# The last head of a graph-attention kernel in two halves of its rows, and the verdict's maxima beside it

### Which function is being tuned?

```python
# x: (8, 2048, 256) f32, adj: (8, 2048, 2048) int32 of 0 and 1; 4 heads of 64
h = jnp.maximum(_layernorm(x), 0.0)
x = x + gnn(h, adj, W, a_src, a_dst, bias, ln_gamma, ln_beta)

def gnn(nodes, adj, ...):
    h = jnp.einsum('bnd,hde->bhne', nodes, W)
    ...                                        # weight = leaky_relu(e_src + e_dst) where adj is an edge
    attention = jax.nn.softmax(weight, axis=-1)
    dst = jnp.einsum('bhij,bhje->bhie', attention, h) + bias
    out = jax.nn.relu(dst) + h
    mu, var = out.mean(-1), out.var(-1)        # over the 64 numbers of a head
    return (out - mu) / jnp.sqrt(var + 1e-6) * ln_gamma + ln_beta
```

### Which lines change?

The last head (n = 31) is finished in two halves of 8 tiles each. Head 30 is finished first, then the first half's front (`last_half(0)`), then the evacuation of the last but one pass, the first half's variance, the byte maximum, the first half's finish (`last_sum(0)`), and then the last pass and the second half. Each half's rows are stored by a DMA of their own. GpSimd's two reductions over the partitions move from `verdict_block` to the end of GpSimd's part of `edges_block`, where they wait for the byte maximum; the three small tiles and two semaphores that they need are declared ahead of it. The diff, without signatures and declarations:

```diff
@@ -847,6 +851,14 @@
                         pool.wait_ge(centred, done(n - 1))
                     cast_unit(nc, pool, adj_rows, edge_dram, edge_cast, n + CASTS_AHEAD,
                               (n + CASTS_AHEAD) % 2)
+
+                pool.wait_ge(byte_done, 1)
+                nc.gpsimd.partition_all_reduce(most[:].rearrange("p a h -> p (a h)"),
+                                               extremes[:].rearrange("p a h -> p (a h)"), P,
+                                               bass.bass_isa.ReduceOp.max)
+                nc.gpsimd.partition_all_reduce(top_byte[:], byte[:], P, bass.bass_isa.ReduceOp.max
+                                               ).then_inc(reduced, 1)
+                pool.wait_ge(reduced, 1)
 
             @block.sync
             def _(sp):
@@ -916,8 +928,12 @@
                         head_window(b, h, False)
                 for h in range(HEADS):
                     head_window(batches - 1, h, True)
-                store_y(batches - 1)
-                sp.wait_ge(y_stored, 16 * (START + batches))
+                for m in (0, 1):
+                    rows = slice(batches * span - (2 - m) * span // 2, batches * span - (1 - m) * span // 2)
+                    sp.wait_ge(y_done, done(heads - 1 + m))
+                    sp.dma_start(in_pairs(out_rows[rows, :]),
+                                 tile_pairs(y[:, m * half_tiles:(m + 1) * half_tiles, :])).then_inc(y_stored, 16)
+                sp.wait_ge(y_stored, 16 * (START + batches + 1))
 
             @block.scalar
             def _(act):
@@ -992,9 +1008,22 @@
                 for h in range(HEADS):
                     head_window(batches - 1, h, True)
                 head_deviation(heads - 2)
+                def last_square(m):
+                    some = slice(m * half_tiles, (m + 1) * half_tiles)
+                    act.wait_ge(centred, done(heads - 1 + m))
+                    nc.scalar.activation(scaled[:, some, :], o[:, some, :], ACT.Square).then_inc(squared, 1)
+
+                def last_deviation(m):
+                    some = slice(m * half_tiles, (m + 1) * half_tiles)
+                    act.wait_ge(var_done, done(heads - 1 + m))
+                    nc.scalar.activation(stat[:, 2, some], stat[:, 1, some], ACT.Sqrt, bias=eps[:, 1:2],
+                                         scale=1.0 / HEAD_DIM).then_inc(dev_done, 1)
+
+                last_square(0)
                 copy_v(passes - 1, slots - 1)
-                square(heads - 1)
-                head_deviation(heads - 1)
+                last_deviation(0)
+                last_square(1)
+                last_deviation(1)
 
             @block.tensor
             def _(pe):
@@ -1207,45 +1236,89 @@
                         for u in range(slots):
                             turn(b, h, u)
                 n = heads - 1
-                evacuate(passes - 2, batches - 1, slots - 2, HEADS - 1)
+
+                def last_half(m):
+
+                    some = slice(m * half_tiles, (m + 1) * half_tiles)
+                    h = HEADS - 1
+                    dve.wait_ge(folded, done(passes - 1 - (1 - m) * slots // 2))
+                    nc.vector.reciprocal(rden[:, some], num[:, some, HEAD_DIM]).then_inc(rden_done, 1)
+                    dve.wait_ge(rden_done, done(n + m))
+                    dve.wait_ge(scale_done, done(n - 1))
+                    nc.vector.tensor_tensor(o[:, some, :], num[:, some, 0:HEAD_DIM], over(rden[:])[:, some, :],
+                                            ALU.mult).then_inc(weighted, 1)
+                    dve.wait_ge(weighted, done(n + m))
+                    nc.vector.tensor_tensor(o[:, some, :], o[:, some, :], row_of_head(bias_b, h)[:, some, :],
+                                            ALU.add).then_inc(biased, 1)
+                    dve.wait_ge(biased, done(n + m))
+                    nc.vector.scalar_tensor_tensor(
+                        out=o[:, some, :], in0=o[:, some, :], scalar=0.0,
+                        in1=h_own[:, some, h * AUG:h * AUG + HEAD_DIM], op0=ALU.max, op1=ALU.add
+                        ).then_inc(h_used, 1)
+                    dve.wait_ge(h_used, done(n + m))
+                    nc.vector.tensor_reduce(stat[:, 0, some], o[:, some, :], axis=AX.X, op=ALU.add
+                                            ).then_inc(summed, 1)
+                    dve.wait_ge(summed, done(n + m))
+                    nc.vector.scalar_tensor_tensor(
+                        out=o[:, some, :], in0=over(stat[:, 0, :])[:, some, :], scalar=1.0 / HEAD_DIM,
+                        in1=o[:, some, :], op0=ALU.mult, op1=ALU.subtract).then_inc(centred, 1)
+
+                def last_variance(m):
+                    some = slice(m * half_tiles, (m + 1) * half_tiles)
+                    dve.wait_ge(squared, done(n + m))
+                    nc.vector.tensor_reduce(stat[:, 1, some], scaled[:, some, :], axis=AX.X, op=ALU.add
+                                            ).then_inc(var_done, 1)
+
+                def last_sum(m):
+
+                    some = slice(m * half_tiles, (m + 1) * half_tiles)
+                    cols = y[:, some, (HEADS - 1) * HEAD_DIM:HEADS * HEAD_DIM]
+                    dve.wait_ge(dev_done, done(n + m))
+                    nc.vector.reciprocal(stat[:, 3, some], stat[:, 2, some]).then_inc(rstd_done, 1)
+                    dve.wait_ge(rstd_done, done(n + m))
+                    nc.vector.scalar_tensor_tensor(out=scaled[:, some, :], in0=o[:, some, :], scalar=-1.0,
+                                                   in1=over(stat[:, 3, :])[:, some, :], op0=ALU.mult,
+                                                   op1=ALU.mult).then_inc(scale_done, 1)
+                    dve.wait_ge(scale_done, done(n + m))
+                    nc.vector.tensor_tensor(scaled[:, some, :], scaled[:, some, :],
+                                            row_of_head(gamma_b, HEADS - 1)[:, some, :], ALU.mult
+                                            ).then_inc(gamma_done, 1)
+                    dve.wait_ge(gamma_done, done(n + m))
+                    nc.vector.tensor_tensor(cols, cols, scaled[:, some, :], ALU.add).then_inc(y_added, 1)
+                    dve.wait_ge(y_added, done(n + m))
+                    nc.vector.tensor_tensor(cols, cols, row_of_head(beta_b, HEADS - 1)[:, some, :], ALU.add
+                                            ).then_inc(y_done, 1)
+
                 invert_deviation(n - 1)
                 scale(n - 1)
+                times_gamma(n - 1, batches - 1, HEADS - 2)
+                add_to_y(n - 1, batches - 1, HEADS - 2)
+                add_beta(n - 1, HEADS - 2)
+                last_half(0)
+                evacuate(passes - 2, batches - 1, slots - 2, HEADS - 1)
                 fold(passes - 2, n, slots - 2)
-                times_gamma(n - 1, batches - 1, HEADS - 2)
+                last_variance(0)
+                dve.wait_ge(checked, done(passes - 1))
+                nc.vector.tensor_reduce(byte[:], any_edge[:].bitcast(U8), axis=AX.XY, op=ALU.max
+                                        ).then_inc(byte_done, 1)
+                last_sum(0)
                 evacuate(passes - 1, batches - 1, slots - 1, HEADS - 1)
                 fold(passes - 1, n, slots - 1)
-                invert_sums(n)
-                add_to_y(n - 1, batches - 1, HEADS - 2)
-                weigh(n)
-                add_beta(n - 1, HEADS - 2)
-                add_bias(n, HEADS - 1)
-                relu_add_h(n, batches - 1, HEADS - 1)
-                head_sum(n)
-                centre(n)
-                variance(n)
-                invert_deviation(n)
-                scale(n)
-                times_gamma(n, batches - 1, HEADS - 1)
-                add_to_y(n, batches - 1, HEADS - 1)
-                add_beta(n, HEADS - 1)
-
-
-def verdict_block(nc, sb, ps, sem, extremes, any_edge, verdict, column):
+                last_half(1)
+                last_variance(1)
+                last_sum(1)
+
+
+def verdict_block(nc, sb, ps, sem, top_byte, most, verdict, column):
 
     with ExitStack() as s:
-        byte = sb(s, "byte", [P, 1], F32)
-        top_byte = sb(s, "top_byte", [P, 1], F32)
-        most = sb(s, "most", [P, 3, HEADS], F32)
         good = sb(s, "good", [P, 5, HEADS], F32)
         all_good = sb(s, "all_good", [P, 1], F32)
-        summed, reduced, step = sem(s, "summed"), sem(s, "reduced"), sem(s, "verdict_step")
+        step = sem(s, "verdict_step")
         with nc.Block() as block:
 
             @block.vector
             def _(dve):
-                nc.vector.tensor_reduce(byte[:], any_edge[:].bitcast(U8), axis=AX.XY, op=ALU.max
-                                        ).then_inc(summed, 1)
-                dve.wait_ge(reduced, 1)
                 nc.vector.tensor_scalar(good[:, 0, :], column[:], MAX_COLUMN, None, ALU.is_le)
                 for n, bound in ((1, MAX_DST), (2, MAX_SRC)):
                     nc.vector.tensor_scalar(good[:, n, :], most[:, n, :], bound, None, ALU.is_le)
```

(19 more changed lines are left out.)

### What does the profiler show before the change?

The page is one execution under the profiler, slowest core; times in us unless marked ns, Lnnn a source line. Parts: engine busy times, 40 slices in busy tenths (PEclk is TensorE's granted clock), DMA queues, the critical chain, the costliest instruction groups (busy, mean ns, idle before and its releaser), DMA issues. The chain is left out here.

```text
span 1648.8 us, 43766 instructions
## 1 busy us (share of the span) xinstructions
PE 1353.1 (82%) x17840; PEld 1195.2 (72%) x17840; DVE 1502.2 (91%) x2548; ACT 1292.9 (78%) x1201; POOL 164.5 (10%) x118
## 2 busy tenths in 40 slices
PE   5988898239988998889799979887989799889980
PEld 3544455139887888888798879886988788888880
DVE  4888899658998999899989998998999899999994
ACT  3878788389987888788878978886988698888800
POOL 0455455400000000000000000000000000000000
PEclk9999999669999999899999989998999899999995
DMA  6999885981495669565956595668567765834101
GB/s 144 243 291 274 282 282 186 318 263 53 85 161 140 149 139 158 143 148 129 181 147 174 119 173 131 180 107 152 130 180 129 130 162 149 155 120 148 46 2 52
DMA packets 215627, 261.99 MB, mean 159 GB/s; under 512 B 147144, under 2 KB 147536, under 8 KB 204880
## 3 DMA queue, kind: packets, MB, share of 16 engines
q1 hardware_dynamic: 212880, 225.62, 44.9%
q0 software_dynamic: 2560, 33.56, 19.6%
HBM read 253.12 MB, written 106.70 MB: 218 GB/s over the span
## 5 line engine op out<-in xcount | busy, mean ns | idle before, releaser
L1014 PE MATMUL m_ps<-uv,mask 128*128 128x130 f16 x8192 | 1026.2, 226 | 87.5 <-DVE other L1056 86.1
L1016 PE MATMUL m_ps<-uv,other 128*128 128x130 f16 x8192 | 1025.7, 227 | 2.2 <-issue 2.2
L939 ACT ACTIVATE bits<-s_row,neg_now 128x2048 int8<-128x2048 f32 x504 | 973.4, 1995 | 7.9 <-DMA s_row<-score_cols 4.4
L1014 PEld LDWEIGHTS m_ps<-uv,mask 128*128 128x128 fp8e4 x8192 | 830.2, 102 | 120.5 <-issue 120.5
L1016 PEld LDWEIGHTS m_ps<-uv,other 128*128 128x128 fp8e4 x8192 | 824.7, 101 | 1.7 <-issue 1.7
L1050 DVE TENSOR_TENSOR mask<-bits,at 128x1024 int32<-128x1024 int32 x256 | 310.8, 1215 | 15.0 <-PE m_ps L1016 9.3
L1056 DVE TENSOR_TENSOR other<-mask,at 128x1024 int32<-128x1024 int32 x256 | 311.0, 1216 | 0.0
L534 PE MATMUL h_ps<-wx,normed_t 128*128 128x296 f32 x512 | 150.2, 439 | 31.5 <-DVE score L626 31.5
L1008 PE MATMUL m_ps<-lone,eps_row 1*128 1x260 f16 x512 | 80.9, 278 | 115.0 <-DMA lone<-h_sum 50.6
L1073 DVE SCALAR_TENSOR_TENSOR parts<-m_ps,rho_now,v_part 128x130 f32<-128x130 f32 x512 | 144.2, 343 | 33.0 <-ACT v_part L948 33.0
L367 POOL TENSOR_TENSOR tables<-whole,tables 128x1040 f16<-128x1040 f32 x64 | 144.6, 2261 | 145.6 <-ACT tables L492 145.6
(11 more groups left out here) (82 smaller groups left out, 840.9 us busy)
## 6 DMA issues: line engine op xcount, KB each, us to landing
uv_rows<-tables SPq DMA_DIRECT2D x32, 1040.0 KB, 8.6
uv<-uv_rows SPq DMA_DIRECT2D x32, 1040.0 KB
edge_pairs<-adj_dram POOLq DMA_DIRECT2D x32, 1024.0 KB, 13.7
s_row<-score_cols SPq DMA_DIRECT2D x32, 1024.0 KB, 7.3
h_rows<-haug SPq DMA_DIRECT2D x8, 2080.0 KB
h_own<-h_rows SPq DMA_DIRECT2D x8, 2080.0 KB, 18.2
xt<-x_dram SPq DMA_DIRECT2D x8, 2048.0 KB, 9.9
y<-x_dram SPq DMA_DIRECT2D x8, 2048.0 KB, 19.1
```

The source lines that it names most:

```text
L939: one = nc.scalar.activation(of_node(bits[q][:].bitcast(I8), j), s_row[q][:], ACT.Sign, scale=-1.0, bias=neg_now[q][:, j:j + 1])
L1014: nc.tensor.matmul(sums[:, it, 0:COLS], tile_of(mask[u % 2], j, it), uv[q][:, j, 0:COLS], start=False, stop=False)
L1016: last = nc.tensor.matmul(sums[:, it, COLS:2 * COLS], tile_of(other[u % 2], j, it), uv[q][:, j, COLS:2 * COLS], start=False, stop=j == til ...
```

### How fast was the old version?

| | |
|---|---|
| time, median of 3 | 1654.58 us (1653.26 to 1656.38) |
| profiled execution, its own time | 1650.53 us |
| its span in the trace | 1648.8 us |
| busy share, VectorE / TensorE / ScalarE / GpSimd | 91% / 82% / 78% / 10% |
| 1603.0 to 1610.0 us | VectorE busy 4.06 us, TensorE 6.31 us |
| 1610.0 to 1628.2 us | VectorE busy 16.31 us, TensorE none |
| 1628.2 to 1636.0 us | no engine busy, DMA engines 75% |
| 1636.0 to 1643.5 us | VectorE busy 3.06 us, GpSimd 0.80 us |
| 1643.5 to 1648.8 us | no engine busy |

### What happened to the run time?

The edit saved 0.61% of the run time.

| | before | after |
|---|---|---|
| time, first comparison, 4 runs each | 1653.92 us (1653.12 to 1656.38) | 1643.98 us (1643.97 to 1645.09) |
| ratio, 95% interval | | 0.9939 (0.9922 to 0.9956) |
| time, second comparison, 22 and 7 runs | 1653.11 us (1650.05 to 1656.05) | 1645.57 us (1641.87 to 1649.11) |
| ratio, 95% interval | | 0.9958 (0.9942 to 0.9973) |
| span of the profiled execution | 1648.8 us | 1642.1 us |

The kernel is faster, by 9.9 us in the first comparison and by 7.5 us in the second. The profiled executions differ by 6.7 us, but the one of after came 1.4 us later to the end of the program. From the start of the last `any_edge` operation, which both kernels do in the same place just ahead of the part that differs, the end is 8.1 us shorter.

The account below looks back on a forecast made before the run. The prediction took one chain behind the last pass's last matmul (VectorE, store, byte maximum, GpSimd, verdict) to set the end: -6.5 +2.2 -2.8 = -7.1 us, so 1654.6 becomes about 1647.5 us, with 8 chances in 10 for 1645.0 to 1650.8.

Parts of the forecast that it names:

- the saving at the store: Output store at the end: first MB hidden behind VectorE's work, the second taking about 4.6 us, saving some 2.8 us.
- the stretch behind the verdict: From the verdict to the program's end: assumed to stay at 5.3 us.
- byte maximum to verdict's first operation: End of the program: byte maximum and GpSimd's reduction move inside the last head's work, so 6.5 us go.
- VectorE's last operation ends: Last head on VectorE: half-size operations, charged 0.71 us each, make it finish at 1630.3, 2.2 us later than before.
- The strongest way to a slower kernel: Last head on VectorE: twenty half-size operations at 1.22 us add 10.8 us, giving 1658 us; slower by over 0.2%: 0.03.

### Why the prediction missed

The kernel was forecast at 1647.5 us with a range from 1645.0 to 1650.8, 7.1 us faster; the first comparison measured 1643.98 us, below the range. The direction and the mechanism were right. What failed is the sizes and the range: the saving at the store was put at 2.8 us and measured 3.2, the stretch behind the verdict was taken to stay and lost 0.5 us, and the range left too little room for how much whole executions spread. Of the 3.5 us between forecast and measurement, 1.0 lies in the end of the program, 0.7 in the starting point (1654.6 us, where the comparison measured 1653.9), and 1.8 are the part of the 9.9 us that the end of the program does not show.

Main cause: the verdict's preparation left the path. Before, 6.5 us passed from the start of the byte maximum, which stood behind the last store, to the verdict's first operation. With the byte maximum and the two GpSimd reductions moved alone, the end of the program (from the last check of the adjacency to the end of the span) was 6.5 us shorter (41.0 us against 47.5) and the median 7.5 us (ratio 0.9959, 0.9946 to 0.9972), as much as the whole change gave beside it (7.5 us, 0.9958). What the two halves add to that, 1.5 us, is seen in the ends of the traces (39.5 against 41.0 us) and not in these medians. Most of these 6.5 us is GpSimd's start-up: with the byte maximum alone moved early nothing was won (47.4 against 47.5 us of end), and with one reduction alone moved early, byte maximum to verdict fell from 6.49 to 2.80 us (one run and one trace of each). Before, the first reduction started 5.7 us behind GpSimd's two configuration instructions, which stood at the start of the verdict's block; the byte maximum ran beside that.

Point by point, in us, from the traces of before and after, with VectorE's end counted from its last check of the adjacency:

| step | forecast | measured |
|---|---|---|
| byte maximum to verdict's first operation | -6.5 | -6.5 (6.49 to 0) |
| VectorE's last operation ends | +2.2 | +2.0 (26.8 to 28.8) |
| from there to the verdict's block | -2.8 | -3.2 (8.0 to 4.8) |
| from the verdict's last operation to the end | 0 | -0.5 (5.5 to 5.0) |
| sum, from unrounded times | -7.1 | -8.1 |

- That moving the byte maximum and GpSimd's reductions takes 6.5 us off the path: right in size, and partly by luck. Why GpSimd's side took 3.8 us was left open; the size held because the change moved both together. The same rows would suggest, wrongly, that moving the byte maximum alone saves its 2.3 us.
- The longer chain of VectorE, forecast at 2.2 us: right to 0.2 us. A half-size operation took 0.69 us, spaced by 0.73 us, where 0.71 was charged. The strongest way to a slower kernel, half operations at nearly full cost, did not happen.
- The store, of which half was to be hidden behind VectorE's work: the mechanism was right, the term too small. From VectorE's end to the verdict's first operation it took 4.8 us, where 4.6 had been charged plus 0.3 for the block. Before, the same stretch took 8.0 us (1628.1 to 1636.1), and not the 7.7 that the forecast's 7.4 and 0.3 make. With one 2 MB store behind the divided head it took 7.9 us.
- "If the 5.3 us behind the verdict stay": they did not quite, and the forecast gave no reason why they should. From the start of the verdict's last operation to the end it took 5.0 to 5.2 us in the kernels with two stores, 5.5 in those with one. What sets this was not tried.
- The range, 1645.0 to 1650.8 us. The remaining 1.8 us of the measured 9.9 are not in the end of the program: run again, with more executions on both sides, the same change gave 7.5 us, and its end was again 8.0 us shorter. The range took the stretch ahead of the end as nearly fixed, and the median of three runs of before, 1654.6 us, as its centre. But 22 runs of before went from 1650.05 to 1656.05 us with a median of 1653.11, and those of the changed kernel from 1641.87 to 1649.11. A range for a median of few runs has to leave room for this spread.

Where the spread comes from is seen only in part. Eight profiled executions, one of each kernel and two of the changed one, reached the last check of the adjacency between 1600.95 and 1608.63 us. The latest was that of the kernel with the halves alone. VectorE's waits in 360 to 1600 us, before:

```profile
engine line waited for: us in total, times, longest us
DVE parts L1073 <- ACT v_part L948: 30.1, 11, 4.5
DVE mask L1050 <- PE m_ps L1016: 9.3, 6, 2.1
```

and with the halves alone:

```profile
DVE parts L1094 <- ACT v_part L956: 31.0, 11, 4.7
DVE mask L1071 <- PE m_ps L1037: 14.6, 6, 3.4
```

The six waits for TensorE near the start of a batch grew by 5.3 us, most of the 7.3 us by which this execution came later to the last check. In the batch with the longest such wait the granted clock (the column behind POOL's) was 0.79 of full speed before:

```profile
1136.05:1152.25 16.20, 8.61 (x107) 7.78 (x105) 13.58 (x20) 8.17 (x5) 0.00 (x0) 0.79 0.60 181
```

and 0.59 with the halves alone, so that more of the stretch ran at the lower of the two levels, 1.2 GHz:

```profile
1139.81:1156.01 16.20, 8.66 (x74) 7.97 (x75) 12.77 (x20) 8.05 (x5) 0.00 (x0) 0.59 0.65 190
```

The clock does not account for all six. The first of them (the row of before, then that of the halves alone) grew by 1.6 us, and in the 16.2 us around it (499.65 to 515.85 and 502.32 to 518.52) the granted clock was 0.79 in both:

```profile
515.45 1.22 DVE L1050 TENSOR_TENSOR mask<-bits,at 128x1024 int32<-128x1024 int32 x1 [0.88 <-PE m_ps L1016]
518.12 1.23 DVE L1071 TENSOR_TENSOR mask<-bits,at 128x1024 int32<-128x1024 int32 x1 [2.51 <-PE m_ps L1037]
```

So what moves these waits from one execution to the next stays open. Neither half of the change touches these stretches. That other places of tiles or code shift them was not excluded kernel by kernel, but in the second comparison the whole change and the verdict alone show no gain beyond what their ends and the spread explain.

The two halves of the change do not add up: the halves alone shortened the end by 3.5 us, the verdict alone by 6.5, both together by 8.1. VectorE's idle time ahead of the last evacuation, 2.9 us, can be filled once, by the first half of the head or by the byte maximum (2.3 us). With both in place VectorE ended 28.8 us behind its last check, with the halves alone 27.1.

### What carries over to other kernels?

An engine's wait that stands behind a short operation may be a start-up that runs beside it; look for what the engine did when its block began, and move that, not the operation. Either way shown here works: let the reductions themselves wait in the block ahead, or issue one reduction of the kind early, where GpSimd idles, and the later one starts at once (0.10 us behind its operand, in one run). Leave the early one room, as it started 9.5 us behind its configuration instructions and took 4.2 us. When a change acts on the end only, count both traces from a late operation that they share, and give the range the spread of whole executions, which here (6.0 us in 22 runs of one kernel) was nearly as large as the gain.

### What did the runs show of the hardware?

GpSimd's first reduction over partitions started 5.6 to 5.8 us behind its configuration instructions in the three kernels that had them in the verdict's block, whether it waited for a semaphore meanwhile or not. In the kernel that issued it some 230 us earlier, right behind a DMA issue of GpSimd, it was 9.5 us. With the configuration instructions more than 200 us back, a reduction started 0.10 to 0.14 us behind the operation that it waited for, after 206 to 223 us of idle GpSimd. The Trainium skill, "GPSIMD Engine Reference", section "Instruction dispatch", says that the first call to a freshly loaded GpSimd kernel pays a load of about 6 us (5.95 us measured there, as the gap behind the configuration instruction less the wait for an event) that no instruction in the profile shows. With nothing to wait for, the gap here was 5.8 us, which agrees. With a wait of 2.3 us for the byte maximum it was 5.7 us, and not the 8 us that the load and the wait one after the other would make: here the start-up ran on beside the wait, and the 2.3 us cost nothing before.

Two stores of 1 MB left 0.3 to 0.5 us less behind the verdict's last operation (5.0 to 5.2 us) than one of 2 MB (5.5 us), which I had not expected and cannot explain from these runs.
